# Attention and mixture of experts: routing of all tokens in one round, and another order of weight transfers

**Profiler page.** How to read it: one execution, slowest core, us unless ns; L and a number is a source line. 1 busy time by engine, 2 the same in 40 slices (tenths; PEclk the granted TensorE clock), 3 DMA queues, 4 the chain that set the end, 5 groups by cost and what they waited for, 6 DMA issues and landing times.

```text
span 1578.2 us, 19243 instructions; the slowest of 8 cores (1547.0 to 1578.2 us)
## 1 busy us (share of the span) xinstructions
PE 1199.2 (76%) x6410; PEld 554.9 (35%) x6410; DVE 664.0 (42%) x1382; ACT 524.2 (33%) x562; POOL 247.6 (16%) x274
## 2 busy tenths in 40 slices
PE   0577888697642037867879999999999999678855
PEld 0232333232111013423435555555555555333322
DVE  4147587777855305553112222222222222115667
ACT  1147879778832023310111111111111121113122
POOL 4000000000000000000223333333333332112220
PEclk9799899898965567989989999999999999888988
DMA  9999999999999999799871272726713911968763
GB/s 243 146 108 109 105 113 109 121 118 120 118 119 121 123 176 243 266 167 169 183 254 43 65 269 65 248 92 230 265 55 132 403 56 38 302 246 291 254 227 133
DMA packets 59214, 262.05 MB, mean 166 GB/s; under 512 B 24782, under 2 KB 25166, under 8 KB 50640
## 3 DMA queue, kind: packets, MB, share of 16 engines
q0 software_dynamic: 38288, 176.72, 60.4%
q1 hardware_dynamic: 18528, 79.92, 13.7%
q10 hardware_dynamic: 2304, 4.20, 0.7%
HBM read 541.45 MB, written 114.82 MB: 416 GB/s over the span
## 4 chain that ended last, share of the span: by engine, by line
PE 57%; DVE 11%; DMA 9%; ACT 8%; issue 6%; another core or an unknown queue 5%; DVEq 4%; ACTq 0%; POOL 0%; SPq 0%; POOLq 0%
PE po L724 11%; PE pg L694 11%; PE pu L700 11%; DMA wbuf<-wb,idxw 4%; ACT arg L803 4%; PE psc L501 4%; PE po L663 4%; PE pq L474 3%; PE pg L645 3%; PE pq L485 2%; DMA wrtb<-wrt 2%; PE pu L652 2%; DVE arg L982 2%; PE pB L532 1%
## 5 line engine op out<-in xcount | busy, mean ns | idle before, releaser
L803 ACT ACTIVATE arg<-arg 128x2048 bf16<-128x2048 bf16 x128 | 237.6, 1900 | 47.7 <-DVE arg L982 47.3
L854 ACT ACTIVATE sg<-pg 128x384 bf16<-128x384 f32 (+1 forms) x161 | 91.8, 571 | 420.1 <-PE pg L694 259.6
L694 PE MATMUL pg<-wbuf,xT 128*128 128x512 bf16 (+1 forms) x936 | 207.3, 365 | 26.2 <-DMA wbuf<-wb,idxw 25.0
L387 POOL DMA_INDIRECT wbuf<-wb,idxw x148 | 146.4, 989 | 424.2 <-PE pu L700 226.9
L1369 DVE TENSOR_TENSOR hb<-sg,pu 128x512 bf16<-128x512 bf16 (+1 forms) x117 | 75.2, 643 | 316.8 <-PE pu L700 316.8
L501 PE MATMUL psc<-arg,vspb 128*16 128x512 bf16 x512 | 148.2, 420 | 77.3 <-ACT arg L803 76.9
L700 PE MATMUL pu<-wbuf,xT 128*128 128x512 bf16 (+1 forms) x936 | 204.5, 361 | 0.0
L724 PE MATMUL po<-wbuf,hT 128*128 128x512 bf16 x858 | 193.5, 382 | 7.8 <-DMA wbuf<-wb,idxw 7.8
L982 DVE TENSOR_TENSOR arg<-pjw,qw 128x2048 bf16<-128x2048 bf16 x128 | 154.6, 1223 | 48.0 <-PE psc L501 44.5
L861 ACT ACTIVATE yo<-po 128x512 f32<-128x512 f32 x94 | 55.9, 597 | 257.0 <-PE po L724 215.1
L645 PE MATMUL pg<-xmfm,wbuf 128*128 128x512 bf16 x352 | 89.1, 399 | 58.9 <-DMA wbuf<-wp 58.0
(11 more groups left out here) (177 smaller groups left out, 1079.4 us busy)
## 6 DMA issues: line engine op xcount, KB each, us to landing
wb<-wp POOLq DMA_DIRECT2D x12, 2048.0 KB, 284.0
eo_d<-yo SPq DMA_DIRECT2D x39, 512.0 KB
wb<-wp POOLq DMA_DIRECT2D x6, 2816.0 KB, 336.3
wbuf<-wp POOLq DMA_DIRECT2D x6, 2048.0 KB, 57.3
wb<-wp POOLq DMA_DIRECT2D x6, 1536.0 KB, 309.1
wbuf<-wp POOLq DMA_DIRECT2D x3, 2816.0 KB, 92.7
x<-x SPq DMA_DIRECT2D x4, 2048.0 KB, 23.1
x_d<-x SPq DMA_DIRECT2D x16, 512.0 KB, 131.6
```

What stands on the lines that cost most here:

```text
L387: e.indirect_dma_start(out=wbuf[b][:, PBASE[q]:PBASE[q] + PIECE[q]], out_offset=None, in_=d_wb[q][0:n * 128, :], in_offset=bass.IndirectOf ...
L694: r = e.matmul(pg[n % 2][:, 0:w], xT[j % 2][:, k * 128:(k + 1) * 128], wbuf[buf_of(j)][:, o:o + w], start=(k == 0), stop=(k == HC - 1))
L803: e.activation(arg[n % NARG][:], arg[n % NARG][:], AF.Tanh).then_inc(S["s_tanh"], 1)
```

**Timings so far.**

| | us |
|---|---|
| median of 3 runs (1567.55 to 1568.23) | 1567.75 |
| the profiled execution's own time | 1579.92 |
| its span, slowest core | 1578.2 |
| TensorE busy | 1199.2 (76%) |
| VectorE busy | 664.0 (42%) |
| ScalarE busy | 524.2 (33%) |
| GpSimd busy | 247.6 (16%) |

**Task.**

```python
def layer(x):                      # x: [8, 2048, 1024] f32
    x = x + layernorm(attn(layernorm(x)))
    return x + layernorm(moe(layernorm(x)))
def attn(x):                       # window of K = 16 around each token
    local_proj = (x_pad @ w2)[:, idx]; q = x @ w1
    score = tanh(local_proj + q[:, :, None, :]) @ v
    return einsum('btk,btkh->bth', softmax(score), x_pad[:, idx])
def moe(xf):                       # E = 8 experts, top 2, I = 1408
    topk_w, topk_idx = top_k(softmax(xf @ w_router.T), 2)
    topk_w = topk_w / (topk_w.sum(-1) + 1e-20)
    y = sum over the token's two experts e of topk_w * ((silu(xf @ wg[e]) * (xf @ wu[e])) @ wd[e])
    return y + (silu(xf @ wg_s) * (xf @ wu_s)) @ wd_s      # the shared expert
```

**Change tried.**

- Routing is one round for all 2048 tokens. The work of each engine stands at fixed slots (one after each chunk of `shared(0)` and `shared(1)`, 30 in all); the ranks come from running sums over token tiles on VectorE and three matmuls. The norm, statistics and transposes of the first four tiles move into the end of attention.
- Pieces 0 and 2 of the shared weights are issued once the last span's projections and ten bands are done, behind 17 of the cast pieces; the fifth row's other pieces follow them.
- The sixth row's piece 0 is cast before the first expert's weights are loaded, its pieces 1 to 3 behind the last piece of the last expert.

```diff
+STAT_AT = {k: (6 + k,) for k in range(10)}
+ROOT_AT = {1: 1, 5: 2, 9: 3}
+XM_AT = {3: (4, 5), 4: (6, 7), 7: (8, 9), 8: (10, 11), 11: (12, 13), 12: (14, 15)}
+K_LOGITS, K_SOFT, K_FIRST, K_SECOND, K_WEIGHT, K_PLACE, K_TAB, K_PICK = 14, 14, 15, 16, 17, 18, 21, 28
+PAIR_AT = {19: range(0, 4), 20: range(4, 8), 23: range(8, 12), 24: range(12, 16),
+           25: range(16, 20), 26: range(20, 26), 27: range(26, 32)}
+NSLOT = 2 * (IC + 4)
...
-            for q in range(NP):
+            for q in (0, 2, 1, 3):
                 e.wait_ge(S[f"ld_s{q}"], 16)
                 store_weights(R_SHARED, q, "st_s")
             for m in range(M1):
-                for q in {M0: (0, 1, 2), M0 + 1: (3,)}.get(m, ()):
+                for q in {M0 - 1: (0,), M0: (1, 2), M0 + 1: (3,)}.get(m, ()):
...
-            for row in range(NCAST):
+            for row in range(NCAST - 2):
                 for q in range(NP):
                     cast(row, q)
+            cast(NCAST - 2, 0)
...
+                if s in (6, 7):
+                    e.wait_ge(S[f"cv_{NCAST - 1}_{q}"], 16)
...
+            e.wait_ge(S["t_q"], NSP * HC)
+            e.wait_ge(S["t_p"], NSP * HC)
+            e.wait_ge(S["t_band"], 10)
+            for q in (0, 2):
+                cast_in(1, R_SHARED, q, f"ld_s{q}")
+            for q in range(1, NP):
+                cast(NCAST - 2, q)
             attention_over(e)
             e.wait_ge(S["s_z"], TT)
-            for q in range(NP):
+            for q in (1, 3):
                 cast_in(1, R_SHARED, q, f"ld_s{q}")
+            cast(NCAST - 1, 0)
             e.wait_ge(S["s_xm"], TT)
             e.wait_ge(S["st_x2"], 16 * TT)
             for q in range(NP):
                 cast_in(0, R_FIRST, q, f"ld_e{q}")
             e.wait_ge(S["t_u"], IC)
+            e.wait_ge(S["t_lg"], 1)
...
             cast_in(1, R_LAST, 3, "lw3_1")
+            for q in range(1, NP):
+                cast(NCAST - 1, q)
             e.wait_ge(S["v_tab"], 1)
             for s in range(NJ):
...
+            def logits():
+                e.wait_ge(S["v_xe"], TT)
+                for tau in range(TT):
+                    for k in range(HC):
+                        o = k * 512 + tau % 4 * 128
+                        r = e.matmul(pth[:, tau * E:(tau + 1) * E], xmfm[tau // 4][:, o:o + 128],
+                                     wrt[:, k * E:(k + 1) * E], start=(k == 0), stop=(k == HC - 1))
+                r.then_inc(S["t_lg"], 1)
...
+            def router():
+                for k in range(NSLOT):
+                    for tau in XM_AT.get(k - 1, ()):
+                        xm_transpose(tau)
+                    if k == K_LOGITS:
+                        logits()
+                    if k == K_WEIGHT:
+                        ranks()
+                    for n in PAIR_AT.get(k - 1, ()):
+                        pair(n)
+                    if k == K_PICK + 1:
+                        pick()
                     yield
...
+            e.wait_ge(S["v_xe"], 4)
             shared(0, 0, 0, 1, lambda q: e.wait_ge(S[f"ld_s{q}"], 16), slots)
...
+            def router():
+                for k in range(NSLOT):
+                    if k - 1 in ROOT_AT:
+                        affine3(ROOT_AT[k - 1])
+                    for tau in STAT_AT.get(k, ()):
+                        stats3(tau)
+                    if k in ROOT_AT:
+                        variance3(ROOT_AT[k])
+                    for tau in XM_AT.get(k - 1, ()):
+                        take_xt(tau)
+                    if k == K_SOFT:
+                        soft()
...
+                    if k == K_TAB:
+                        e.wait_ge(S["ld_iota"], 16)
+                        tables()
+                    for n in PAIR_AT.get(k, ()):
                         pair(n)
...
```

More of the change, by code:

```diff
@@ L65 @@
     "v_nmx", "s_exp", "v_ub", "t_utr", "v_wtb", "t_band", "v_bev", "s_z", "v_x2", "st_x2",
-    "cv_0", "cv_1", "cv_2", "cv_3", "cv_4", "cv_5",
+    "cv_0", "cv_1", "cv_2", "cv_3", "cv_4", "cv_5_0", "cv_5_1", "cv_5_2", "cv_5_3",
     "st_s0", "st_s1", "st_s2", "st_s3", "st_l0", "st_l1", "st_l2", "st_l3",
@@ L198, in build_program @@
         colf = [en(nc.sbuf_tensor(f"colf{k}", [128, TT], F32)) for k in range(2)]
-        ohc = [en(nc.sbuf_tensor(f"ohc{i}", [128, 128], F16)) for i in range(4)]
+        ohca = en(nc.sbuf_tensor("ohca", [128, 512], F16))
+        ohc = [ohca[:, i * 128:(i + 1) * 128] for i in range(4)]
+        pre = [ohca[:, i * 192:(i + 1) * 192].bitcast(BF16) for i in range(2)]
         lst = en(nc.sbuf_tensor("lst", [128, 128], F16))
         sel = en(nc.sbuf_tensor("sel", [128, NJ], F16))
-        mb = en(nc.sbuf_tensor("mb", [128, 4 * E], BF16))
-        rt = en(nc.sbuf_tensor("rt", [128, 224], F32))
+        rt = en(nc.sbuf_tensor("rt", [128, 352], F32))
         tb = en(nc.sbuf_tensor("tb", [128, NJ * E], F32))
@@ L345, in cast @@
             def cast(row, q):
+                sem = f"cv_{row}" if row < NCAST - 1 else f"cv_{row}_{q}"
                 rows = slice(row * 128, (row + 1) * 128)
@@ L348, in cast @@
                             in_=d_wp[q][rows, :].rearrange("p (c j) -> (p c) j", j=1024)).then_inc(
-                    S[f"cv_{row}"], 16)
+                    S[sem], 16)
             def cast_in(b, row, q, sem):
@@ L382, in load @@
                 if q == 0 and s % 2 == 0 and i <= 3:
-                    for row in (n - 2, n - 1):
+                    for row in range(n - 2, min(n, NCAST - 1)):
                         e.wait_ge(S[f"cv_{row}"], 16 * NP)
+                if s in (6, 7):
+                    e.wait_ge(S[f"cv_{NCAST - 1}_{q}"], 16)
                 if s == 3:
@@ L586, in wait_po @@
                     e.wait_ge(S["v_po"], m - M1)
[L588 to L631, removed]
@@ new lines, in xm_transpose @@
+            def xm_transpose(tau):
+                bank = ptx if tau % 2 == 0 else pthb
+                e.wait_ge(S["s_xm"], tau + 1)
+                if tau >= 2:
+                    e.wait_ge(S["v_xe"], tau - 1)
+                for c in range(HC):
+                    r = e.transpose(bank[:, c * 128:(c + 1) * 128],
+                                    xm[tau % XR][:, c * 128:(c + 1) * 128], idb[:])
+                r.then_inc(S["t_xt"], 1)
+            def logits():
[6 more added lines that the diff above has]
+                r.then_inc(S["t_lg"], 1)
@@ new lines, in ranks, with pair @@
+            def ranks():
+                e.wait_ge(S["v_oh"], 1)
+                e.matmul(pth[:, 128:256], trib[:], pre[1][:, 64:192], start=True, stop=False)
+                e.matmul(pth[:, 128:256], onesb[:], pre[0][:, 56:184], start=False, stop=True)
+                e.matmul(pth[:, 256:264], onesb[:], pre[0][:, 184:192], start=True, stop=True).then_inc(
+                    S["t_rk"], 1)
+            def pair(n):
+                e.wait_ge(S["v_pos"], 1)
+                e.wait_ge(S["v_ohc"], n + 1)
+                e.matmul(pth[:, 0:128], ohr[n % 4][:], ohc[n % 4], start=(n == 0),
+                         stop=(n == 2 * TT - 1)).then_inc(S["t_lst"], 1)
@@ new lines, in pick @@
+            def pick():
+                e.wait_ge(S["v_lst"], 1)
+                e.matmul(pth[:, 0:NJ], lst[:], sel[:], start=True, stop=True).then_inc(S["t_sel"], 1)
+            def router():
[10 more added lines that the diff above has]
+                        pick()
@@ L668, in shared @@
                     step(slots)
-            for _ in router(0, 1):
-                pass
-            slots = router(1, NSP)
+            for tau in range(4):
+                xm_transpose(tau)
+            slots = router()
+            e.wait_ge(S["v_xe"], 4)
             shared(0, 0, 0, 1, lambda q: e.wait_ge(S[f"ld_s{q}"], 16), slots)
@@ L817, in scalar_program, with root3, norm3 @@
                         query(sp + 1, (i - 9) // 3)
+            def root3(sp):
+                r3 = stat["r3"][:, sp * 4:sp * 4 + 4]
+                e.wait_ge(S["v_var3"], sp + 1)
+                e.activation(r3, r3, AF.Sqrt).then_inc(S["s_sqrt3"], 1)
+            def norm3(tau):
+                e.wait_ge(S["v_aff3"], tau // 4 + 1)
+                if tau >= XR:
+                    e.wait_ge(S[f"st_xm{tau % XR}"], 16 * (tau // XR))
+                    e.wait_ge(S["t_xt"], tau - XR + 1)
+                e.activation(xm[tau % XR][:], x2[:, tau * H:(tau + 1) * H], AF.Identity,
+                             bias=stat["a3"][:, tau:tau + 1],
+                             scale=stat["r3"][:, tau:tau + 1]).then_inc(S["s_xm"], 1)
+                e.wait_ge(S["s_xm"], tau + 1)
+                e.dma_start(out=xm_tp[:, tau, :], in_=xm[tau % XR][:]).then_inc(
+                    S[f"st_xm{tau % XR}"], 16)
+            def router():
+                for k in range(NSLOT):
+                    if k - 1 in ROOT_AT:
+                        root3(ROOT_AT[k - 1])
+                    for tau in XM_AT.get(k, ()):
+                        norm3(tau)
+                    if k == K_SOFT + 1:
```

(156 more changed lines are left out.)

30 lines of the change are left out of this document (removed).

**After the run.** Run time went up by 0.85%.

The changed kernel took 1584.47 us (median of 5 runs, the least 1577.85) against 1567.55 us before. Some executions are slower whatever the kernel, with a lower TensorE clock on half of the cores, so every ratio and every range of times from here on is of the others alone. The ratio is 1.0085 with an interval of 1.0062 to 1.0107: slower by 0.85%, some 13 us, where 1551 us was forecast.

The account below looks back on a forecast made before the run. Transfers, not TensorE, were taken as the bound: 10, 6 and some 2 us of idle DMA time make 18 us, less 1 to 2 us for TensorE's low clock. Forecast 1551 us, 1532 to 1567 in 8 of 10 cases.

Parts of the forecast that it names:

- TensorE is not what bounds this part, and it would wait some 60 us: Ahead of block 2: transfers bind; shared expert ends near 650 to 690 us, then TensorE waits some 60 us for GpSimd's queue.
- what is won or lost at block 2 passes to the end: From block 2 on: TensorE sets the pace, so a start at about 790 instead of 808 us carries through.
- the 18 us in which the DMA engines were idle would be filled: DMA engines before block 2: idle 10 of 44 us, 6 of 105 us, some 2 before 577; filled, 18 us gained.
- what is transferred ahead of block 2 stays the same: Queue before block 2: everything transferred ahead of it still is, so only the engines' idle 18 us can be gained.
- priced the pieces at 55 us: Between the last expert's piece and block 2's load: three cast pieces, 6.55 MB at 119 GB/s, take 55 us.
- most routing stalls would go: Shared stage: the change removes most routing stalls; TensorE was busy only 73.6 of the 105 us from 670 to 775.
- The forecast way to the other side: Routing's VectorE steps stretch the shared stage to 735 us, block 2 passes 820, time about 1583 us; slower overall 0.15.

**Why the prediction was wrong.**

**The main cause.** Three pieces of the sixth expert's cast, 6.55 MB, were taken from the front of GpSimd's queue and put directly ahead of block 2's load. That load moves nothing, but it landed only when what was issued before it had: issued at 725.0 us on the slowest core, it released TensorE only at 811.9, after a wait of 65.6 us (69 us on the mean of the cores; 8 us before). With those three pieces issued behind block 2's load, one in each of the queue's next three rounds, and nothing else changed, block 2 began at 734.1 instead of 803.5 us, and the time was 3.1% under the kernel before instead of 0.85% over it.

**Right: TensorE is not what bounds this part, and it would wait some 60 us.** The prediction said that the shared expert would begin some 65 us earlier and end at 650 to 690 us, and TensorE then wait about 60 us. It began 69 us earlier and ended at 691 us on the mean (758 before), and the wait was 69. The prediction also said that what is won or lost at block 2 passes to the end; from block 2 on both kernels took the same (760.8 and 759.4 us). With the three pieces issued behind block 2's load that part grew to 770.5 us, so not all of a gain passes on.

**Wrong: the 18 us in which the DMA engines were idle would be filled.** This is the step that carried the sum, and it failed. Up to block 2 the engines were idle for 12.8 us on the mean of the cores before and 12.2 us after (block 2's start less the packets' time divided by 16 engines; in the trace from which the 18 us were read, 14 us on its core by this sum). On core 6 the gap moved from 640 to 700 us (share 0.87) to 560 to 640 us (0.77). GpSimd's queue was empty for 39.5 us there, from 558.5 to 598.0 on the mean, since the first expert's weights overwrite the rows that are normalized, and the sixteenth tile was only done then. That wait had been taken as one that ends in time. It is itself lengthened by the transfers: a tile's store took up to 69 us among the weights, ScalarE has a ring of six tiles, and it waited 36 us for such stores on the mean of the cores, and not at all in the kernel before. Issuing the first expert piece by piece filled that gap (0.94) but pushed the tiles back by 30 us and opened another (0.67); that kernel took 1.7% more than the one before.

**Wrong: what is transferred ahead of block 2 stays the same.** The prediction said that everything that was transferred ahead of block 2 still is. More was: 126.9 MB instead of 123.1, and the packets took 791 us of the 16 engines instead of 781. That is the loss: packets 10.7 us more, idle time 0.6 us less, block 2 10 us later. The growth is on SyncE's queue (39.0 instead of 35.5 MB, 114 instead of 100 us); GpSimd's packets took 663 instead of 667 us. Most of it is the store of the last expert's fourth weight piece, 2.88 MB, which the kernel before issued at 785 us and finished behind block 2's start, and which the changed one issued at 733 us, beside the cast pieces. It landed at 803.0 us on the mean, 5 us behind the last cast piece, and on each of the eight cores TensorE began block 2 within 0.4 to 0.6 us of that landing. How much of the loss this store makes by itself no run shows.

In order of GpSimd's queue: the work ahead of the first expert was done 56 us earlier, of the 62 us that the three cast pieces took at the front; the gap was 6 us shorter; the first expert took 2 us more; the last expert's last piece landed 74 instead of 66 us behind it; the three cast pieces took about 67 us; block 2 followed 5 instead of 10 us behind. In sum -56 - 6 + 2 + 8 + 67 - 5 = +10 us, which is what block 2 lost. The prediction had priced the pieces at 55 us, from 119 GB/s in the attention stage, which is the rate of all queues together.

**Wrong: most routing stalls would go.** The shared stage took 188.7 us before and 191.5 after; with the new routing and the old order of transfers it took 191.3, and that kernel was 0.6% slower than before. The stalls for VectorE's one-hot columns of the token list (25.9 us) fell to 5.0 us at most on the mean of the cores, but TensorE's waits in this stage for ScalarE's normalized tiles, which wait for their stores, rose from 7.9 to 30.7 us; in the run with the old order it waited 37.5 us for a result tile instead. This cost little here, as block 2's wait hid it.

**The forecast way to the other side** named a time, about 1583 us, that is close to the measured 1584.47, but this is luck: it had the right place and the wrong cause. The shared stage was to stretch to 735 us and put block 2 past 820; the stage ended at 691, block 2 began at 804, and the queue did the damage without the stretch.

Of the Trainium skill, the page "DMA: Bandwidth & Descriptors", section "Issuing engines are not separate DMA queues", says that transfers started by ScalarE, SyncE and GpSimd run on the same 16 engines and interleave. The traces agree: the same 256 KB store, on ScalarE's queue, landed after 2.3 us with the weights' queue empty and after 69.3 us with it full.

**What to carry to other kernels.**

Where the transfers are full up to some point of the program, list what must land ahead of that point; what leaves the list makes it earlier, reordering inside it did not here, and what moves up from behind joins the list, as a store did here. A transfer that is needed later does not belong in an in-order queue ahead of one that TensorE waits for, even if that one moves nothing: issue it behind, in pieces that fit the slack. Before counting a gap in the transfers as free, look at what closes the gate before it; if that is a store on the same engines, filling the gap moves the gate.

**What the hardware showed that was not expected.**

- Weights that are issued earlier can make a kernel slower through small stores: when the first expert's weights were issued piece by piece instead of all behind the last tile, the median time to landing of the normalized tiles' 256 KB stores rose from 18.8 to 40.5 us on core 6 and ScalarE's waits for them from 38.8 to 66.2 us; block 2 began 12 us later than in the changed kernel.
- DRAM to DRAM casts of the same 6.55 MB took 62 us right behind attention and about 67 us beside the stores of the last expert's weights.
- An empty load on GpSimd's queue landed only behind a store of another queue that was issued after it: on core 6 the load was issued at 725.0 us, SyncE's store at 744.2; the last cast piece landed at 806.3, the store at 811.5, and the load released TensorE at 811.9. The same order, with the store 0.4 to 0.6 us ahead of TensorE's start, stands on all eight cores; why is not shown.
- After 65 us of standing, TensorE's granted clock was 0.50 (1.2 GHz) in the stretch from 775 to 816 us, and block 2's first 16 matmuls took 3.57 and 2.94 us instead of 1.73 each: 3 us, once.
